# A graph kernel's setup: a quarter of x loaded by GpSimd, three groups of blocks evacuated by VectorE, src indices finished first

### What is the reference?

```python
radial = _gaussian_smearing(distances)
row, col = (edge_index[0], edge_index[1])          # src, dst
edge_features = jnp.concatenate([x[row], x[col], radial], axis=-1)
h = silu(edge_features @ Wm1 + bm1)
h = silu(h @ Wm2 + bm2)
messages = h @ Wm3 + bm3
out = jax.ops.segment_sum(messages, col, num_segments=x.shape[0])
...
x = _layernorm(x + _L0_gnn_ref(x, edge_index, edge_attr_16, edge_weight, ...), axis=-1)
x = _layernorm(x + _L1_gnn_ref(x, edge_index, edge_attr_128, ...), axis=-1)
```

### Which lines change?

The last twelve full blocks of x and the partial block are now issued by GpSimd, one block to a transfer, with one semaphore `xg` for all 13; ScalarE issues three transfers of x instead of five. VectorE does both copies (to `xT` and to `stp`) of the first three groups, ahead of its work on indices, and ScalarE those of the other ten. TensorE transposes the src indices ahead of group 7 and not 3, and the dst indices ahead of group 11 and not 6. VectorE computes `gis` right after src's halves are copied, ahead of dst's. One count in a later wait is adapted, since two semaphores no longer carry x.

```diff
--- before.py
+++ after.py
@@ -170,7 +170,7 @@
 
 PRO = ("z0", "zx", "z1", "brow", "cst", "risrc", "ridst", "ld", "c0", "c1", "b3", "r0", "rt", "r1", "r2", "xt", "xtc",
        "r3", "bsr", "relrow", "rd", "rb", "rel", "flag", "c2", "wt", "c3", "wready", "pp", "pv", "qp", "qv", "tp", "tq",
-       "acc0", "lim") + tuple(f"pt{i}" for i in range(6))
+       "acc0", "lim", "xg") + tuple(f"pt{i}" for i in range(6))
 LAYER = (tuple(f"rb{i}" for i in range(3)) + tuple(f"qw{i}" for i in range(NQW)) + tuple(f"gp{i}" for i in range(NGP))
          + tuple(f"wb{i}" for i in range(4))
          + ("rsq", "rad", "oh", "od", "otd", "cnt", "h1p", "h1", "h2p", "h2", "w", "acch", "zacch", "rks", "rk", "rkm", "rkr",
@@ -358,25 +358,28 @@
             e.wait_ge(s["tp"], 13 * 16)
             e.wait_ge(s["tq"], 13 * 16)
 
+
+        XV = 3
+
         def prologue_act(e):
             S.dma_start(cst[:, :], A["consts"][:, 0:NCST]).then_inc(s["cst"], 16)
             e.wait_ge(s["z0"], 1)
             S.copy(sp1[:, 0:1], zerof[:, 0:1])
-            for j in range(4):
+            for j in range(3):
                 S.dma_start(x_sb[:, 12 * j:12 * j + 12, :], A["x"][12 * j * P:(12 * j + 12) * P, :].rearrange(
                     "(b p) f -> p b f", p=P)).then_inc(s[f"pt{j}"], 16)
-            e.wait_ge(s["zx"], 1)
-            S.dma_start(x_sb[0:N - FULL * P, FULL, :], A["x"][FULL * P:N, :]).then_inc(s["pt4"], 16)
-            for t in range(14):
+            for t in range(XV, 14):
                 q = t
                 if q < 13:
                     nq = min(4, NB - 4 * q)
                     e.wait_ge(s["xt"], q + 1)
+                    e.wait_ge(s["xtc"], XV)
                     S.copy(xT[:, 4 * q * P:(4 * q + nq) * P], banks[5 + q % 2][:, 0:nq * P]).then_inc(s["xtc"], 1)
                 q = t - 1
-                if q >= 0:
+                if q >= XV:
                     nq = min(4, NB - 4 * q)
                     e.wait_ge(s["pp"], q + 1)
+                    e.wait_ge(s["pv"], XV)
                     S.copy(stp[q][:, 0:nq, :].rearrange("p i f -> p (i f)"), banks[(0, 7)[q % 2]][:, 0:nq * P]).then_inc(s["pv"], 1)
             for q in range(13):
                 nq = min(4, NB - 4 * q)
@@ -384,7 +387,10 @@
                 S.copy(stq[q][:, 0:nq, :].rearrange("p i f -> p (i f)"), banks[1 + q % 4][:, 0:nq * P]).then_inc(s["qv"], 1)
 
         def prologue_pool(e):
-            pass
+            for b in range(36, FULL):
+                G.dma_start(x_sb[:, b, :], A["x"][b * P:(b + 1) * P, :]).then_inc(s["xg"], 16)
+            e.wait_ge(s["zx"], 1)
+            G.dma_start(x_sb[0:N - FULL * P, FULL, :], A["x"][FULL * P:N, :]).then_inc(s["xg"], 16)
 
         def prologue_dve(e):
             V.memset(zerof, 0.0).then_inc(s["z0"], 1)
@@ -406,6 +412,14 @@
                     V.tensor_tensor(bres[0:1, k, :], cur, bpart[0:1, k, :], ALU.subtract).then_inc(s["c1"], 1)
                     e.wait_ge(s["c1"], 2 * k + 2)
                     cur = bres[0:1, k, :]
+            for t in range(XV + 1):
+                if t < XV:
+                    e.wait_ge(s["xt"], t + 1)
+                    V.tensor_copy(xT[:, 4 * t * P:(4 * t + 4) * P], banks[5 + t % 2][:, :]).then_inc(s["xtc"], 1)
+                if t > 0:
+                    e.wait_ge(s["pp"], t)
+                    V.tensor_copy(stp[t - 1][:, :, :].rearrange("p i f -> p (i f)"), banks[(0, 7)[(t - 1) % 2]][:, :]).then_inc(
+                        s["pv"], 1)
             nt = 0
             for k, name, u in SETS:
                 e.wait_ge(s["ri" + name], RI)
@@ -422,13 +436,15 @@
                         V.tensor_copy(dstc[:, :, m0:m0 + n], banks[1 + nt % 4][:, :].rearrange(
                             "p (s m) -> p s m", s=4)[:, :, 0:n]).then_inc(s["r1"], 1)
                         nt += 1
+                if u == 0:
+                    e.wait_ge(s["r1"], 4)
+                    V.scalar_tensor_tensor(out=mds0, in0=hi["s"][:, :, :], scalar=128.0, in1=lo["s"][:, :, :],
+                                           op0=ALU.mult, op1=ALU.add).then_inc(s["r2"], 1)
+                    e.wait_ge(s["r2"], 1)
+                    V.tensor_copy(gis[:, :, :], mds0).then_inc(s["r2"], 1)
             e.wait_ge(s["r1"], 8)
-            V.scalar_tensor_tensor(out=mds0, in0=hi["s"][:, :, :], scalar=128.0, in1=lo["s"][:, :, :],
-                                   op0=ALU.mult, op1=ALU.add).then_inc(s["r2"], 1)
             V.scalar_tensor_tensor(out=rel[:, :, :], in0=hi["d"][:, :, :], scalar=128.0, in1=lo["d"][:, :, :],
                                    op0=ALU.mult, op1=ALU.add).then_inc(s["r2"], 1)
-            e.wait_ge(s["r2"], 1)
-            V.tensor_copy(gis[:, :, :], mds0).then_inc(s["r2"], 1)
             e.wait_ge(s["r2"], 3)
             for t in (lo["s"], hi["s"], lo["d"], hi["d"]):
                 for v in doubled(t):
@@ -485,8 +501,8 @@
             nt = 0
             e.wait_ge(s["cst"], 16)
             for t in range(14):
-                if t in (3, 6):
-                    u = t // 6
+                if t in (7, 11):
+                    u = t // 11
                     e.wait_ge(s["r0"], 4 * u + 4)
                     for n, m0 in SPANS:
                         for srcr in (rlf, rhf):
@@ -498,7 +514,10 @@
                             nt += 1
                 q = t
                 if q < 13:
-                    e.wait_ge(s[f"pt{q // 3}"], 16)
+                    if q < 9:
+                        e.wait_ge(s[f"pt{q // 3}"], 16)
+                    else:
+                        e.wait_ge(s["xg"], 13 * 16)
                     e.wait_ge(s["zx"], 1)
                     e.wait_ge(s["xtc"], q - 1)
                     for j in range(min(4, NB - 4 * q)):
@@ -1376,7 +1395,7 @@
 
         def look_loaded(e, i):
 
-            e.wait_ge(s[f"pt{i % NLK}"], PT + 48 * ((i - C1 - (i - C1) % NLK) // NLK + 1))
+            e.wait_ge(s[f"pt{i % NLK}"], (PT if i % NLK < 3 else 0) + 48 * ((i - C1 - (i - C1) % NLK) // NLK + 1))
 
         def rest_sp(e):
 
```

### What did one profiled run look like?

The page is one execution under the profiler, slowest core; times in us unless marked ns, Lnnn a source line. Parts: engine busy times, 40 slices in busy tenths (PEclk is TensorE's granted clock), DMA queues, the critical chain, the costliest instruction groups (busy, mean ns, idle before and its releaser), DMA issues.

```text
span 2753.4 us, 44066 instructions
## 1 busy us (share of the span) xinstructions
PE 1792.3 (65%) x12349; PEld 1558.6 (57%) x12447; DVE 1665.9 (61%) x5512; ACT 1368.7 (50%) x3959; POOL 1503.9 (55%) x1572
## 2 busy tenths in 40 slices
PE   5487878777887787876543334677665565666670
PEld 5366666666666676665433334666655554655560
DVE  3565657665676676876435435777744544555568
ACT  3465656665665666875224434666632322223224
POOL 2466666666666666655556665566654555445410
PEclk9698989998898999988655555777776766767795
DMA  6365655654333333333433335666654544545541
GB/s 187 87 148 121 147 131 134 140 132 114 86 87 85 84 84 86 82 88 97 123 84 99 98 96 144 182 171 179 180 145 131 153 137 127 157 138 171 148 140 47
DMA packets 336885, 342.10 MB, mean 124 GB/s; under 512 B 67138, under 2 KB 266684, under 8 KB 336634
## 3 DMA queue, kind: packets, MB, share of 16 engines
q1 hardware_dynamic: 279998, 231.80, 32.7%
q0 software_dynamic: 50176, 104.07, 12.8%
q10 hardware_dynamic: 6460, 3.34, 0.5%
HBM read 246.09 MB, written 90.16 MB: 122 GB/s over the span
## 4 chain that ended last, share of the span: by engine, by line
PE 34%; issue 23%; DVE 16%; ACT 10%; another core or an unknown queue 10%; DVEq 3%; SPq 2%; DMA 0%; ACTq 0%
PE bank L1633 9%; PE bank L998 5%; PE bank L1286 4%; PE bank L1298 4%; PE bank L1612 4%; PE bank L1295 3%; PE bank L1259 3%; DVEq L739 2%; DVE rt L975 1%; ACT L760 1%; ACT L1078 1%; DVE ring L1159 1%; ACT ring L1064 1%; DVE ring L1169 1%
## 5 line engine op out<-in xcount | busy, mean ns | idle before, releaser
L921 POOL DMA_INDIRECT gtab<-ring,idx x784 | 755.5, 964 | 604.7 <-ACT ring L940 281.7
L1048 POOL DMA_INDIRECT ra<-ptab,gis x784 | 748.2, 954 | 520.8 <-remote 212.6
L998 PE MATMUL bank<-ring 128*128 128x78 f32 x1568 | 310.7, 352 | 305.0 <-issue 257.1
L937 ACT ACTIVATE rt<-rt 128x256 f32<-128x256 f32 x536 | 216.8, 406 | 513.9 <-DVE rt L977 382.7
L998 PEld LDWEIGHTS bank<-ring 128*128 128x128 f32 x1568 | 284.2, 264 | 319.1 <-issue 268.2
L1298 PEld LDWEIGHTS bank<-cst,ra 128*128 128x128 f32 x1568 | 227.9, 203 | 180.9 <-issue 180.4
L1633 PE MATMUL bank<-ring 128*128 128x130 f32 x1312 | 246.2, 339 | 119.1 <-issue 99.1
L1064 ACT ACTIVATE ring<-bank 128x512 f32<-128x512 f32 x196 | 116.6, 595 | 365.3 <-remote 350.9
L1633 PEld LDWEIGHTS bank<-ring 128*128 128x128 f32 x1312 | 215.8, 245 | 142.8 <-issue 120.5
L1286 PE MATMUL bank<-wm,ring 128*128 128x128 f32 x1568 | 249.6, 301 | 58.4 <-issue 50.5
L1298 PE MATMUL bank<-cst,ra 128*128 128x128 f32 x1568 | 241.5, 289 | 58.5 <-issue 57.4
(11 more groups left out here) (284 smaller groups left out, 3652.1 us busy)
## 6 DMA issues: line engine op xcount, KB each, us to landing
ring<-in_edge_attr SPq DMA_DIRECT2D x196, 256.0 KB
ring<-gtab SPq DMA_DIRECT2D x89, 393.0 KB
gtab<-ring SPq DMA_DIRECT2D x36, 687.8 KB
ra<-in_edge_weight SPq DMA_DIRECT2D x132, 128.0 KB
ring<-gtab SPq DMA_DIRECT2D x49, 327.5 KB
ring<-reld SPq DMA_DIRECT2D x196, 78.0 KB
ring<-gtab SPq DMA_DIRECT2D x49, 262.0 KB
ra<-ptab,gis POOLq DMA_INDIRECT x784
```

The lines of the kernel that those rows point to most:

```text
L921: G.indirect_dma_start(out=gtab[group_of(i)][:, :], out_offset=bass.IndirectOffsetOnAxis(ap=idx[:, n, i:i + 1], axis=0), in_=row[i % NE][: ...
L937: k = S.activation(prl[i % NPR][:, n, :], prl[i % NPR][:, n, :], ACT.Identity, accum_out=lgs[i % 2][:, n:n + 1])
L998: k = T.matmul(bk[:, 256:256 + W], row[i % NE][:, n, 0:H], od2[i % NO2][:, n, :], start=(first and n == 0), stop=(n == 3), skip_group_chec ...
L1048: G.indirect_dma_start(out=gp[i % NGP][:, n, :], out_offset=None, in_=ptab[:, :], in_offset=bass.IndirectOffsetOnAxis(ap=gis[:, n, i:i + 1 ...
```

### How long did it take before?

| what | value |
|---|---|
| median time (3 runs) | 2748.35 us, from 2737.84 to 2752.0 |
| profiled execution: its own time, span of the trace | 2755.25 us, 2753.4 us |
| busy: TensorE, VectorE, ScalarE, GpSimd | 1792.3, 1665.9, 1368.7, 1503.9 us |
| mean granted TensorE clock | 0.78 of full speed |
| chain of waits, share of the span | TensorE 34%, issue 23%, VectorE 16%, ScalarE 10% |
| first gather of ptab; first copy of the layer | 47.16 us; 81.15 us |

### Did it help?

The edit hardly moved the run time (+0.34%).

| | before | after |
|---|---|---|
| median time | 2742.8 us (42 executions, 2720.53 to 2758.84) | 2750.97 us (42 executions, 2730.27 to 2781.2) |
| profiled execution: its own time, span of the trace | 2755.25 us, 2753.4 us | 2740.08 us, 2738.2 us |
| first gather; first copy of the layer | 47.16 us; 81.15 us | 47.79 us; 86.35 us |

The kernel is slower: the ratio of the times is 1.0034, with a 95% interval of 1.0019 to 1.0049, so by 5 to 13 us. This ratio is that of the mean times without two slow executions of the changed kernel (2776.91 and 2781.2 us); the medians in the table give 1.0030. Executions of one kernel scatter by 9 to 10 us (standard deviation), and the two profiled ones lie the other way round (2755.25 before, 2740.08 after). So the two spans can't be compared as a whole.

A forecast was written before the change was run, and what follows sets the result against it. VectorE's index work was taken to limit the first 45 us: 8.83 - 2.3 - 1 = 5.5 us, maybe 7, reaching the end, so 2748.35 - 6 = 2742 us. The range was 2729 to 2752 us.

The forecast's parts named there:

- The step that failed: In the setup, VectorE's idle time before the src transposes shrinks from 8.83 to little over 2.03 us, some 6.5 us.
- The start of the index work: In the setup, VectorE's index work still begins when src has landed; sharing transfers with x may cost another 1 us.
- The hold of ScalarE: In the setup, first copies move from 21.82 us to about 8 us; ptab groups would be done near 34 us.
- That the end of the setup moves with the first gather: The first gather (47.16 us) moves 6 to 7 us earlier, and the setup's end (80.01 us) with it.
- The rival I gave: Later stages get a TensorE clock two hundredths lower, costing about 24 us, so 2766 us; chance of over 0.5% slower 0.08.

### Why was the prediction wrong?

I had forecast a gain of 6 us, from 2748.35 to 2742 us; the kernel takes 2750.97 us against 2742.8 us, a ratio of 1.0034 (1.0019 to 1.0049), so a loss. That 2750.97 us lies in my range (2729 to 2752 us) is luck: the time of before that I had started from was a median of three executions, 5.6 us above that of 42.

**Main cause.** The change moves the transposes of the src and dst indices behind x groups 6 and 10 in TensorE's fixed order, and so puts the index work, which now sets the start of the qtab products, behind a transfer of x. In the trace of the changed kernel VectorE's src halves are ready by 22.66 us, but TensorE can't pass group 6 until 26.48 us, when the third transfer of x has landed; the src transposes come at 29.10 us and not 26.95 us, the dst copies at 37.00 us and not 33.45 us. TensorE, done with the ptab groups, then stands idle 3.88 us for VectorE's statistics, and behind that it gets half its clock from 44 to 50 us, which costs about 2.7 us more. Shown: with the setup run alone, the change costs 3.9 us (102.63 against 98.71 us), and with only the transposes put ahead of groups 4 and 7 instead of 7 and 11, everything else of the change kept, it takes 97.54 us. In the full kernel that edit brings the ratio to the kernel before back to 0.9997 (0.9972 to 1.0021).

**The step that failed.** "Only its idle time shrinks, from 8.83 us to a little over the 2.03 us that the transposes take." I took the src transposes to come at once when the halves are ready, because ScalarE no longer held TensorE up. I didn't ask what stands ahead of them in TensorE's fixed order: groups 3 to 6 of x, two of which wait for data to land. The idle time became 7.46 us. This term was 6.5 us and is 1.4 us. With the transposes put ahead of groups 4 and 7 the idle time is 1.21 us, so the step would have held for that order.

**The start of the index work** was taken to follow src's landing, with 1 us taken off for the transfers that src shares. It moved by 3.4 us, from 16.60 to 20.04 us. Src did land later, at 19.2 us (16.6 us before), but VectorE was also busy until 20.04 us with its copy of the third product, which comes ahead of the indices in its program and waits for a group of x from the second transfer. So this term ate more than the whole gain of the idle time. Taking `gis` ahead of the dst work puts another 1.5 us of operations (0.98 and 0.57 us) between the src and the dst copies, but these are then gone from behind the dst copies: the statistics came 2.2 us later than before (44.38 and 42.19 us), not 3.5.

**The hold of ScalarE** was read rightly: the first copy moved from 21.82 to 8.33 us, and the ptab groups end at 40.6 us, some 3 us earlier than before. But I had said 34 us, and nothing waits for that alone: TensorE then stood idle 3.88 us for VectorE.

**TensorE's clock inside the setup** was not in my sum. Behind that idle stretch the granted clock between 44 and 50 us was 0.50 (1.00 before). The small products took 2.3 us for 1.3, and ScalarE's second copy of a qtab product started 3.8 us behind the start of these products, where it had been 2.1. With the gathers left out the qtab products of both setups start at the same time (46.02 and 46.04 us) and take 13.47 and 11.21 us; there the half clock is the larger part of the loss. With the transposes ahead of groups 4 and 7 TensorE has no such idle stretch, and the 98 products take 11.21 us again.

**That the end of the setup moves with the first gather** held for the burst, not for what comes behind it. While GpSimd issues its 24 gathers, 1.25 us each, the signals of TensorE's finished work reach ScalarE and VectorE later and later, and the last ones only once the burst is over (why, the runs don't show). In the setups run alone the last such wait ends 2.0 us later than before, as the first gather is 2.0 us later, and with the transposes ahead of groups 4 and 7 it ends 3.0 us earlier, with a gather 3.1 us earlier. But in the kernel before only VectorE's copy at 80.01 us and three short operations were left by then, 1.1 us up to the layer. In the changed kernel the last two copies of qtab products, the weights' transposes, another round between the two engines (82.57 to 84.96 us) and a store that SyncE issues behind the last of qtab (landed at 86.1 us) were left, 3.8 us. With the gathers left out the changed setup takes 80.44 us and that of before 77.32 us, so 3.1 us of the difference are there without the burst; that it adds the other 0.8 us is not shown.

**The rival I gave**, a lower TensorE clock in the later stages, wasn't needed: the mean granted clock is 0.78 in both traces, and the loss goes with the place of the transposes. The clock did take part, but inside the setup.

**What stays open.** The setup accounts for 3.9 us by the runs of it alone and 5.2 us by the two traces; the full kernel lost 5.2 to 13.4 us by its interval. Up to the last gather of the first layer the two traces differ by 8.3 us (1268.5 and 1276.8 us), but one trace of each can't tell that from scatter. If the layer adds something to the late start, it isn't shown. Nor was it tried how much of the wait at group 6 GpSimd's transfers make: the last part of the third transfer of x landed at 25.7 to 27.5 us in the five traces with them and at 23.0 to 24.5 us in the three without, and while they alone don't cost the time, the new order would have met it earlier without them.

### What carries over to other kernels?

When work is moved back in an engine's fixed order so that it "comes later anyway", list what is put ahead of it and what each of those pieces waits for: a piece that waits for data holds up everything behind it, and the path that ends last should never stand there. An idle time that you count as gained is gained only if the engine that ends it is free at that moment. An engine that finishes early and then waits can lose more than the wait: read its granted clock behind it. And when the stage is 3% of a kernel that scatters by 9 us, run the stage alone: four executions placed the loss that 42 of the full kernel could only bound.

### What did the runs show of the hardware?

**A burst of gathers delays TensorE's signals.** With 24 indirect transfers issued by GpSimd in a row, copies by ScalarE that wait only for a product ran 2.3, 3.7, 5.1 and 10.7 us behind the copy before them, all four for products that TensorE had done by 59.41 us; with no gathers and the full clock each ran 0.31 us behind it. In five of the six traces with gathers the last such wait ended 4.9 us after the last gather was issued (in the changed kernel issued at 77.71 us, wait ended at 82.57 us), in that of the kernel before 2.9 us after (77.10 and 80.01 us). The time without the profiler shows it too: the setups take 21.4 and 22.2 us longer with the gathers. By what path they hold the signals up isn't shown.

**TensorE's clock was halved behind a short idle stretch.** In the changed kernel TensorE stood idle 3.88 us up to 44.44 us, and its granted clock was 0.50 from 44 to 50 us; in the changed setup without gathers it stood idle 3.87 us, with the same 0.50 from 44 to 50 us. In the kernel before, where it went from the ptab groups straight into the next products, it was 1.00 there.

**One sixteenth of a transfer can be 10 us late.** Of the 16 increments that the third transfer of x (768 KB) makes, the trace of the changed kernel has 15 at 16.0 to 16.6 us and the last at 26.4 us; between 17 and 26 us the DMA engines were busy for only 0.26 of the time. In all eight traces the last increment of this transfer came 9.2 to 11.0 us behind the others. In that of the kernel before it came at 23.0 us, the others by 13.4 us, and nobody waited for it, since the old order had group 6 at 34.18 us. The Trainium skill, page "DMA: Bandwidth & Descriptors", section "Why a DMA increments its semaphore by 16 and not by 1", says that each DMA engine that takes part adds its own increment once its share has landed, and that a transfer uses as many engines, up to 16, as the largest number that divides the slowest dimension of both its sides. The trace agrees with the first: the wait at group 6 ended at 26.48 us, with the last increment. By the second, the index transfers of 67 rows (134 KB, a prime number of rows) would go through a single engine. That they are what the late sixteenth of x stood behind would fit this and src's own late landing at 19.2 us (its transfer of 128 rows had landed by 9.9 us), but no run tried it.
